# A recommendation tower on 8 cores: 6 gathers without a memset ahead, row numbers made by POOL, second layer of tile 0 split around the last batch, and the gram copied two banks at a time

## The chip, the cores and the metric

The kernel runs on 8 cores of one Trainium2 chip, all with the same program on different samples. The metric is the time of one execution in microseconds (us), that of the slowest core. Engines are called as in the profile: PE (TensorE), DVE (VectorE), ACT (ScalarE), POOL (GpSimd) and SP (SyncE, which only issues DMAs here).

## The reference

```python
e = stack([tbl_f[ids[:, f]] for f in range(27)], axis=1)   # 2048 samples x 27 features x 128
dot = einsum('bnd,bmd->bnm', e, e)                          # 27 x 27 gram matrix of each sample
z = dot[:, iu, ju]                                          # its 351 pairs above the diagonal
h = concatenate([z, dense_ctx], axis=1)                     # 367 columns
h = maximum(h @ W_top1 + b_top1, 0)                         # 512
h = maximum(h @ W_top2 + b_top2, 0)                         # 256
y = h @ W_top3                                              # 1
```

All in float32. Nine tables have 1000 rows, nine have 1250, eight have 12500 and one has 125000.

## The kernel before

**Samples.** Each core has 256 samples, in two tiles (k = 0, 1) of 128. A sample's 27 rows of 128 numbers are wanted turned, with the 128 along the partitions, in `et` (27 columns of each group of 32; the 5 others are zeros, written by a DVE memset, L738).

**Ten small tables by one-hot matmul.** SP loads them whole (L315, L317), in chunks of 128 rows; the first in two halves. They are taken in six units, u = 0 to 3 of two tables each, u = 4 and 5 of one. For a unit PE spreads the ids over the partitions (`spread_ids`, L357), and an engine compares them with the row numbers `rowno`, a small array loaded by SP (L312), into `onehot`. DVE does so for all units but the fifth (`build`, L703); ACT builds the fifth, u = 4, in two parts of 4 chunks (`build_part`: an Abs into `distance`, L597, then a Relu, L600). From the third table on, a table is split into a high and a low half (`make_hi` on ACT, L606; `make_lo` on DVE, L712, which reads two SBUF arrays), and PE multiplies both by the one-hot (`onehot_unit`, L378).

**Seventeen tables by gather.** POOL issues 34 indirect DMAs (L342), 17 for each tile, each of which fetches 128 rows of 512 bytes into one slot of `gath`. Sixteen of a tile's seventeen are four steps of four gathers; a step r holds 16 features of 32 samples. The seventeenth ("wide") holds one feature of all 128 samples. In tile 0 it comes after two steps, in tile 1 first. Between two gathers POOL writes a memset of 320 columns into `spacer` (L339), and waits for it. PE turns a step with four transposes into one bank (`transpose_step`, L389), and ACT copies it to `et` (`move_unit`, L551).

**Gram.** A batch b is 16 samples: four products of a 128 x 128 piece of `et` with 108 of its own columns, into one of four banks (`gram_batch`, L423). Eight batches make a tile; two batches belong to each step of gathers. ACT and DVE copy the diagonal blocks to `gram`, two copies each for every batch (`move_gram`, L559), and a bank is written again after both.

**Tower.** DVE turns `gram` by 32 x 32 blocks (L720, L723); ACT and DVE pick the pairs into `prod` (L571, L576, L581); PE turns these (`turn_pairs`, L438), ACT and DVE copy them out (L641, L764), and PE does the three layers (L441, L477, L488), with bias and relu on ACT (L657) and DVE (L730).

**Order.** Every engine runs a list written by hand. PE's ends so: batches 4 and 5 of tile 1, the transposes of the last step, batches 6 and 7, layer 2 of tile 0 whole, then layer 1 of tile 1 with its `turn_pairs`, layer 2 of tile 1, layer 3 of tile 0, layer 3 of tile 1:

```python
            gram_ready(1, 2)
            gram_batch(1, 4)
            gram_batch(1, 5)
            transpose_step(1, 3)
            gram_ready(1, 3)
            gram_batch(1, 6)
            gram_batch(1, 7)

            pe.wait_ge(weights_loaded, 64)
            layer2(0)
            layer1_last_tile()
            layer2(1)
            layer3(0)
            layer3(1)
```

Of the kernel before, what the change touches and what calls it, by code (L numbers as in the profile page):

```python
# [9 lines left out]
EMB = 128  # L10
# [34 lines left out]
ACT_UNIT = 4  # L45
ACT_CHUNKS = 4
PARTS = CHUNKS[OH_UNITS[ACT_UNIT][0]] // ACT_CHUNKS
RUNS = [[2, 2, 4]] + [{8: [4, 4], 10: [4, 3, 3] if len(OH_UNITS[u]) == 2 else [5, 5]}[CHUNKS[OH_UNITS[u][0]]] for u in range(1, NU)]
# [25 lines left out]
QUADS = (FEATS - NO) // 4  # L74
QUAD_SAMPLES = 32
STEPS = TILE // QUAD_SAMPLES
WIDE = list(range(NO + 4 * QUADS, FEATS))

GATHERS = []
for k in range(TILES):  # L80
    wide = [("wide", k, slot) for slot in WIDE]
    steps = [[("quad", k, r, i) for i in range(QUADS)] for r in range(STEPS)]
    if k == 0:
        GATHERS += steps[0] + steps[1] + wide + steps[2] + steps[3]
    else:
        GATHERS += wide + steps[0] + steps[1] + steps[2] + steps[3]


def gather_rows(number):

    gather = GATHERS[number]
    if gather[0] == "wide":
        return [(gather[1], p, gather[2]) for p in range(TILE)]
    _, k, r, i = gather
    return [(k, QUAD_SAMPLES * r + p % QUAD_SAMPLES, NO + 4 * i + p // QUAD_SAMPLES) for p in range(TILE)]

# [4 lines left out]
FIRST_WARMERS = 9  # L101
LATER_WARMERS = 3
SPACER = 320
BATCHES = TILE // 4 // GRAM_MM
STEP_BATCHES = BATCHES // STEPS
# [29 lines left out]
def build(nc, a):  # L135
# [5 lines left out]
    with ctx:  # L141
# [25 lines left out]
        spacer = sb("spacer", [128, SPACER])  # L167
# [5 lines left out]
        distance = raw_then_products[:, 0:ACT_CHUNKS * PER_CORE].rearrange("p (c s) -> p c s", s=PER_CORE)  # L173
        gath = sb("gath", [TILE, len(GATHERS), EMB])
        et = sb("et", [EMB, TILES, TILE * 32])
# [23 lines left out]
        def raw(t):  # L199
# [4 lines left out]
        p_gram = [pb(f"p_gram{s}") for s in range(GRAM_BANKS)]  # L204
# [13 lines left out]
        rowno_loaded = sem("rowno_loaded")  # L218
# [4 lines left out]
        first_half_loaded = sem("first_half_loaded")  # L223
# [7 lines left out]
        gathered = [sems(f"gathered{k}_", STEPS) for k in range(TILES)]  # L231
# [22 lines left out]
                + WIDES[1] + [("tg", 1, r) for r in range(STEPS)])  # L254
        FIRST_GATHERED = ("tg", 0, 0)
        BEFORE_GRAM = RING.index(("tg", 0, STEPS - 1)) + 1
        BANK_OF = [before_gram[i % 4] if i < BEFORE_GRAM else p_ring[i % 2] for i in range(len(RING))]
        AFTER_BATCH = {3: WIDES[1] + [("tg", 1, 0)], 6: [("tg", 1, 1)]}
# [7 lines left out]
        def builder(u):  # L266

            return "act" if u == ACT_UNIT else "dve"

        def wait_built(eng, u, c):  # L270

            if u == ACT_UNIT:
                eng.wait_ge(built["act"], c // ACT_CHUNKS + 1)
            else:
                before = sum(len(RUNS[v]) for v in range(u) if v != ACT_UNIT)
                ends = list(itertools.accumulate(RUNS[u]))
                eng.wait_ge(built["dve"], before + 1 + sum(end <= c for end in ends))
# [17 lines left out]
        l2_sums = [[p[:, 0:TILE] for p in banks] for banks in (p_ring, (p_a, p_b))]  # L295
# [14 lines left out]
        def _(sp):  # L310
            sp.dma_start(idx_parts[:, :, :], a["ids_gather"]).then_inc(idx_loaded, 16)
            sp.dma_start(rowno[:, :], a["rowno"]).then_inc(rowno_loaded, 16)  # L312
            for half, loaded in enumerate((first_half_loaded, raw_loaded[0])):
                columns = slice(half * CHUNKS[0] * EMB // 2, (half + 1) * CHUNKS[0] * EMB // 2)
                sp.dma_start(raw(0)[:, columns], a["onehot_tbl_0"][:, columns]).then_inc(loaded, 16)  # L315
# [14 lines left out]
        def _(pool):  # L330
            pool.wait_ge(ones_made, 1)
# [14 lines left out]
        def _(pe):  # L346
# [14 lines left out]
            def onehot_unit(u):  # L361
                unit = ("oh", u)
                wait_bank(unit)
                for i, t in enumerate(OH_UNITS[u]):
# [5 lines left out]
                    for p, (table, made, count) in enumerate(passes):  # L370
                        pe.wait_ge(first_half_loaded if t == 0 else made, count)
                        for c in range(CHUNKS[t]):
                            if t == 0 and c == CHUNKS[t] // 2:
                                pe.wait_ge(made, count)
# [7 lines left out]
            def transpose_step(k, r):  # L382
# [3 lines left out]
                pe.wait_ge(gathered[k][r], 16 * QUADS)  # L386
                wait_bank(unit)
                for i in range(QUADS):
                    last = nc.tensor.transpose(bank(unit)[:, i * TILE:(i + 1) * TILE], gath[:, GATHERS.index(("quad", k, r, i)), :], ident[:, :])  # L389
# [16 lines left out]
            def gram_ready(k, r):  # L406

                wait_moved(pe, max([("oh", NU - 1), ("tg", k, r)] + WIDES[k], key=RING.index))
# [17 lines left out]
            def keep_warm(count):  # L426

                for _ in range(count):
                    nc.tensor.matmul(p_gram[1][:, 0:TILE], zeros[:, :], zeros[:, :], start=True, stop=True)
# [15 lines left out]
            def layer1_first_tile():  # L445
# [4 lines left out]
                for m in range(H1 // 128):  # L450
                    for e in ("act", "dve"):
                        pe.wait_ge(gram_moved[e], BATCHES + m + 1)
                    for b in range(NB):
                        layer1_block(0, b, m)

            def layer1_last_tile():

                turn_pairs(1, 0)
                pe.wait_ge(zt_ready["act"], 3)
# [13 lines left out]
            def layer2(k):  # L473
                for c in range(H1 // 128):
                    wait_h1(pe, k, c)
                    for m in range(H2 // 128):
# [15 lines left out]
            keep_warm(FIRST_WARMERS)  # L492
            for u in range(4):
                spread_ids(u)
            keep_warm(LATER_WARMERS)
# [7 lines left out]

            pe.wait_ge(pads_zeroed, 1)
            for b in range(BATCHES):
                if b % STEP_BATCHES == 0:
# [327 lines left out]
```

## Time and profile before

| | |
|---|---|
| median of 3 runs | 79.26 us (79.25 to 79.99) |
| the profiled execution | 79.69 us |
| its span on the slowest core (core 5) | 78.0 us |
| spans of the 8 cores | 75.0 to 78.0 us |
| mean granted TensorE clock of the cores | 0.956 to 1.000 |
| busy: PE / DVE / ACT / POOL | 65.4 / 49.8 / 42.5 / 48.9 us |

The span runs from the first to the last instruction of a core; the profiled execution has 1.69 us around it. Busy time is what an engine's instructions take; PE's matmuls overlap, so that a busy PE is not one at its peak. Times are counted from the start of the span of the core that is named.

### The profile page before, as it was taken

To read this page: it belongs to the slowest core of one execution; us is meant where nothing else is said; L and a number is where in the kernel's file an instruction comes from. 1 tells how busy PE (TensorE), PEld (TensorE's weight loads), DVE (VectorE), ACT (ScalarE), POOL (GpSimd) and SP (SyncE) were. 2 spreads that over 40 slices of the span, in tenths; PEclk is the share of its full clock that TensorE was granted. 3 is DMA by queue.
4 is the path that set the end of the run, shared out by engine and by line. 5 is a ranking of instruction groups with operands and counts; after the bars stand their busy time and mean duration, and the time that the engine had idled before them with its cause. 6 is when DMAs were issued, how large, how long until landed. Compare 5 with 4: busy or idle time off the path is not lost.

```text
span 78.0 us, 1251 instructions; the slowest of 8 cores (75.0 to 78.0 us)
## 1 busy us (share of the span) xinstructions
PE 65.4 (84%) x454; PEld 59.9 (77%) x454; DVE 49.8 (64%) x77; ACT 42.5 (55%) x84; POOL 48.9 (63%) x73
## 2 busy tenths in 40 slices
PE   3999949999989938999989994994799249989990
PEld 3989538879869827999979993993699139969970
DVE  1428999999999999995007763496585301592311
ACT  2400023468399999959276894773483351445330
POOL 5788788887888878979878887888874000000000
PEclk9999999999999996599999999999999995799999
DMA  0769999999999971111122111211112000000000
GB/s 10 35 132 385 317 290 303 282 330 326 308 321 298 324 302 55 36 40 27 34 50 59 38 34 34 63 42 34 34 40 67 2 0 0 0 0 0 0 0 1
DMA packets 4268, 9.07 MB, mean 116 GB/s; under 512 B 1787, under 2 KB 1798, under 8 KB 4262
## 3 DMA queue, kind: packets, MB, share of 16 engines
q1 hardware_dynamic: 3154, 6.75, 27.8%
q0 software_dynamic: 1088, 2.23, 11.1%
q8 instruction: 3, 0.05, 0.3%
q14 instruction: 3, 0.02, 0.1%
q10 hardware_dynamic: 20, 0.01, 0.1%
HBM read 8.99 MB, written 0.00 MB: 115 GB/s over the span
## 4 chain that ended last, share of the span: by engine, by line
POOL 60%; PE 16%; issue 12%; DMA 7%; ACT 2%; DVE 1%; POOLq 0%
POOL gath L342 43%; POOL spacer L339 16%; DMA gath<-in_gather_tbl,idx 5%; PE p_gram L423 5%; PE p_gram L441 4%; DMA idx_parts<-in_ids_gather 2%; PE p_ring L477 2%; ACT et L551 1%; PE p_ring L488 1%; PE p_a L477 1%; PE p_b L477 1%; PE p_ring L389 1%; PE p_a L438 1%; DVE y_sb L793 0%; ACT raw_then_products L641 0%
## 5 line engine op out<-in xcount | busy, mean ns | idle before, releaser
L342 POOL DMA_INDIRECT gath<-in_gather_tbl,idx x34 | 34.7, 1020 | 9.4 <-POOL spacer L339 8.1
L559 DVE COPY raw_then_products<-p_gram 32x108 f32<-32x108 f32 x32 | 11.1, 346 | 15.2 <-PE p_gram L423 12.0
L423 PE MATMUL p_gram<-et 128*128 128x108 f32 x128 | 17.0, 294 | 1.4 <-ACT et L551 1.4
L423 PEld LDWEIGHTS p_gram<-et 128*128 128x128 f32 x128 | 16.4, 209 | 1.9 <-ACT et L551 1.3
L559 ACT COPY raw_then_products<-p_gram 32x108 f32<-32x108 f32 x32 | 10.8, 337 | 6.2 <-PE p_gram L423 5.7
L606 ACT CAST table_hi<-raw_then_products 128x1024 fp32r<-128x1024 f32 (+1 forms) x8 | 8.5, 1089 | 9.6 <-DMA raw_then_products<-in_onehot_tbl 9.6
L339 POOL MEMSET spacer<- 128x320 f32 x33 | 12.5, 379 | 0.0
L551 ACT COPY et<-p_ring 128x512 f32<-128x512 f32 (+1 forms) x10 | 8.8, 950 | 2.7 <-PE p_ring L389 2.7
L712 DVE TENSOR_TENSOR table_lo<-raw_then_products,table_hi 128x1024 fp32r<-128x1024 f32 (+1 forms) x8 | 9.7, 1250 | 0.0
L378 PE MATMUL p_gram<-onehot,table_hi 128*128 128x256 f32 x50 | 8.3, 311 | 1.4 <-DVE onehot L703 1.4
L703 DVE TENSOR_TENSOR onehot<-p_gram,rowno 128x2048 fp32r<-128x2048 f32 x4 | 8.9, 2274 | 0.0
L551 ACT COPY et<-p_gram 128x512 f32<-128x512 f32 (+1 forms) x6 | 5.6, 940 | 6.1 <-PE p_gram L378 3.6
L378 PEld LDWEIGHTS p_gram<-onehot,table_hi 128*128 128x128 f32 x50 | 7.2, 213 | 1.8 <-DVE onehot L703 1.6
L378 PE MATMUL p_gram<-onehot,raw_then_products 128*128 128x256 f32 x32 | 7.6, 387 | 1.2 <-DVE onehot L703 1.2
L378 PE MATMUL p_gram<-onehot,table_lo 128*128 128x256 f32 x50 | 7.9, 306 | 0.4 <-issue 0.4
L378 PEld LDWEIGHTS p_gram<-onehot,raw_then_products 128*128 128x128 f32 x32 | 5.8, 190 | 2.5 <-issue 1.5
L378 PEld LDWEIGHTS p_gram<-onehot,table_lo 128*128 128x128 f32 x50 | 7.2, 213 | 0.6 <-issue 0.6
L389 PE MATMUL p_ring<-ident,gath 128*128 128x128 f32 x28 | 4.4, 280 | 3.8 <-DMA gath<-in_gather_tbl,idx 3.8
L703 DVE TENSOR_TENSOR onehot<-p_b,rowno 128x2048 fp32r<-128x2048 f32 (+1 forms) x4 | 7.4, 1877 | 0.0
L441 PE MATMUL p_gram<-raw_then_products,w 126*128 126x128 f32 x48 | 6.1, 278 | 0.8 <-ACT raw_then_products L641 0.8
L441 PEld LDWEIGHTS p_gram<-raw_then_products,w 126*128 126x128 f32 x48 | 5.7, 192 | 1.2 <-issue 0.6
L389 PEld LDWEIGHTS p_ring<-ident,gath 128*128 128x128 f32 x28 | 3.1, 141 | 4.5 <-DMA gath<-in_gather_tbl,idx 4.3
(59 smaller groups left out, 65.9 us busy)
## 6 DMA issues: line engine op xcount, KB each, us to landing
raw_then_products<-in_onehot_tbl SPq DMA_DIRECT2D x8, 512.0 KB, 7.0
w<-in_w SPq DMA_DIRECT2D x3, 256.0 KB
raw_then_products<-in_onehot_tbl SPq DMA_DIRECT2D x1, 640.0 KB
gath<-in_gather_tbl,idx POOLq DMA_INDIRECT x34
raw_then_products<-in_onehot_tbl SPq DMA_DIRECT2D x2, 256.0 KB
w<-in_w SPq DMA_DIRECT2D x1, 512.0 KB
idx_parts<-in_ids_gather SPq DMA_DIRECT2D x1, 34.0 KB, 1.9
ids_rows<-in_ids_onehot ACTq DMA_DIRECT2D x1, 10.0 KB
```

The lines of the kernel that those rows point to most:

```text
L339: pool.memset(spacer[:, :], 0.0).then_inc(spaced, 1)
L342: pool.indirect_dma_start(gath[:, number, :], None, a["gather_tbl"], bass.IndirectOffsetOnAxis(ap=idx[:, number:number + 1], axis=0)).then ...
L378: last = nc.tensor.matmul(out, table[:, c * EMB:(c + 1) * EMB], chosen.bitcast(fp32) if t < F32_TABLES else chosen, start=(p == 0 and c == ...
L389: last = nc.tensor.transpose(bank(unit)[:, i * TILE:(i + 1) * TILE], gath[:, GATHERS.index(("quad", k, r, i)), :], ident[:, :])
L423: last = nc.tensor.matmul(p_gram[u % GRAM_BANKS][:, q * 4 * FEATS:(q + 1) * 4 * FEATS], stat, mov, start=True, stop=True)
L441: out = nc.tensor.matmul(l1_sums[m], w1[0:K1, b, m * 128:(m + 1) * 128], zt[:, k, b, :], start=(b == 0), stop=(b == NB - 1))
L477: last = nc.tensor.matmul(l2_sums[k][m], w2[:, c, m * 128:(m + 1) * 128], h1[:, k, c, :], start=(c == 0), stop=(c == H1 // 128 - 1))
L551: copy(dst, src).then_inc(ring_moved, 1)
L559: last = copy(dst, src)
L606: nc.scalar.copy(table_hi[t % TABS][:, 0:CHUNKS[t] * EMB], raw(t)).then_inc(hi_made, 1)
L703: nc.vector.tensor_tensor(onehot_chunks(u, c0, run), p_ids[u][:, 0:width].unsqueeze(1).to_broadcast([128, run, width]), rowno[:, column:co ...
L712: nc.vector.tensor_tensor(table_lo[t % TABS][:, 0:width], raw(t), table_hi[t % TABS][:, 0:width].bitcast(fp32), ALU.subtract).then_inc(lo_ ...
```

## The change

- **Gathers.** `SPACERS` gives each gather its memset: none for gathers 0 to 5 (gather 0 had none before), 320 columns for the others as before. Tile 1 has five steps in place of four: three of 32 samples (four gathers each) and two of 16 samples (two gathers each). The number of gathers stays 34, in the same order but for that.
- **Row numbers.** Two POOL iotas of 8 and 10 columns write `rowno` ahead of POOL's first other work; the DMA is gone. The first table is loaded in three parts (2, 2 and 4 chunks). `distance` lies in the last eight slots of `gath`, so gather 26 waits for ACT's last part.
- **One-hots.** ACT builds chunks 4 to 7 of unit 2, as its first work, and chunks 0 to 3 of unit 4. DVE builds the rest. ACT writes the zeros of `et` that DVE's memset wrote. PE's warming matmuls are 4 ahead of `spread_ids(0)` and 6 behind it (9 and 3 before).
- **Gram copies.** One copy takes two banks (216 columns) where both are full; the last two batches of tile 1 are copied alone.
- **Order at the end.** The last step has two gathers and one batch behind it. PE does the first half of layer 2 of tile 0, then batch 7, then the second half; layer 3 of tile 0 stands behind the first `turn_pairs` of tile 1. ACT's relus of these stand ahead of its picks of tile 1.

```diff
+ACT_PARTS = [(2, 4, 2), (2, 6, 2), (4, 0, 4)]
+DVE_RUNS = [(0, 0, 2), (0, 2, 2), (0, 4, 4), (1, 0, 4), (1, 4, 4), (2, 0, 4), (3, 0, 4), (3, 4, 4), (4, 4, 4), (5, 0, 5), (5, 5, 5)]
...
+NARROW = 16
+STEPS = [[(0, 32), (32, 32), (64, 32), (96, 32)], [(0, 32), (32, 32), (64, 32), (96, 16), (112, 16)]]
...
-FIRST_WARMERS = 9
-LATER_WARMERS = 3
-SPACER = 320
+FIRST_PARTS = [2, 4, 8]
+FIRST_WARMERS = 4
+LATER_WARMERS = 6
+SPACERS = [0] * 6 + [320] * (len(GATHERS) - 6)
...
-        l2_sums = [[p[:, 0:TILE] for p in banks] for banks in (p_ring, (p_a, p_b))]
+        l2_sums = [[p[:, 0:TILE] for p in banks] for banks in ((p_ring[1], p_ring[0]), (p_a, p_b))]
...
-            sp.dma_start(rowno[:, :], a["rowno"]).then_inc(rowno_loaded, 16)
...
+            column = 0
+            for c in sorted(set(CHUNKS)):
+                last = pool.iota(rowno[:, column:column + c], pattern=[[1, c]], base=0, channel_multiplier=c, allow_small_or_imprecise_dtypes=True)
+                column += c
+            last.then_inc(rowno_made, 1)
             pool.wait_ge(ones_made, 1)
...
-                if number > 0:
-                    pool.memset(spacer[:, :], 0.0).then_inc(spaced, 1)
-                    pool.wait_ge(spaced, number)
+                if SPACERS[number]:
+                    pool.memset(spacer[:, 0:SPACERS[number]], 0.0).then_inc(spaced, 1)
+                    pool.wait_ge(spaced, sum(columns > 0 for columns in SPACERS[:number + 1]))
+                if number == len(GATHERS) - DISTANCE_SLOTS:
+                    pool.wait_ge(built["act"], len(ACT_PARTS))
...
-            gram_ready(1, 0)
-            gram_batch(1, 0)
-            gram_batch(1, 1)
+            gram_batches(0)
+            transpose_step(1, 1)
+            gram_batches(1)
             turn_pairs(0, 0)
-            gram_ready(1, 1)
-            gram_batch(1, 2)
-            gram_batch(1, 3)
-            transpose_step(1, 2)
+            gram_batches(2, 3)
             turn_pairs(0, 1)
             turn_pairs(0, 2)
             layer1_first_tile()
-            gram_ready(1, 2)
-            gram_batch(1, 4)
-            gram_batch(1, 5)
+            gram_batches(4)
             transpose_step(1, 3)
-            gram_ready(1, 3)
-            gram_batch(1, 6)
-            gram_batch(1, 7)
+            gram_batches(5, 6)
+            transpose_step(1, 4)
+            wait_moved(pe, ("tg", 1, 3))
             pe.wait_ge(weights_loaded, 64)
-            layer2(0)
+            layer2(0, 0)
+            gram_batches(7)
+            layer2(0, 1)
             layer1_last_tile()
-            layer2(1)
-            layer3(0)
+            layer2(1, 0, 1)
             layer3(1)
...
-            eng.wait_ge(gram_filled, u + 1)
+            eng.wait_ge(gram_filled, u + n)
             for j in ((0, 1) if engine == "act" else (2, 3)):
-                src = p_gram[u % GRAM_BANKS][32 * j:32 * j + 32, 0:GRAM_MM * 4 * FEATS].rearrange("p (q c m) -> p q c m", c=4, m=FEATS)[:, :, j, :]
-                dst = gram[32 * j:32 * j + 32, k, :].rearrange("p (m g) -> p g m", m=FEATS)[:, GRAM_MM * b:GRAM_MM * (b + 1), :]
-                last = copy(dst, src)
-            last.then_inc(gram_moved[engine], 1)
+                banks = p_grams[32 * j:32 * j + 32, 512 * s:512 * (s + n)].rearrange("p (b x) -> p b x", b=n)[:, :, 0:GRAM_MM * 4 * FEATS]
+                src = banks.rearrange("p b (q c m) -> p b q c m", c=4, m=FEATS)[:, :, :, j, :]
+                dst = gram[32 * j:32 * j + 32, k, :].rearrange("p (m g) -> p g m", m=FEATS)[:, GRAM_MM * b:GRAM_MM * (b + n), :]
+                last = copy(dst.rearrange("p (b q) m -> p b q m", b=n), src)
+            last.then_inc(gram_moved[engine], n)
...
+            build_part(0)
+            build_part(1)
             make_hi(2)
...
-            for q in range(PARTS // 2):
-                build_part(ACT_UNIT, q)
+            build_part(2)
+            make_hi(8)
             move("tg", 0, 0)
             move("oh", 2)
-            make_hi(8)
+            make_hi(9)
             move("tg", 0, 1)
...
+            def relu2(k, m):
+                act.wait_ge(l2_filled, H2 // 128 * k + m + 1)
+                return relu(h2[:, k, m, :], l2_sums[k][m], b2[:, m:m + 1])
...
+            evacuate(4, 2)
+            evacuate(6, 1)
+            move("tg", 1, 4)
+            act.wait_ge(weights_loaded, 64)
+            relu2(0, 0)
+            evacuate(7, 1)
+            relu2(0, 1).then_inc(h2_ready["act"], 1)
             pick_first(1)
```

## Rows read from the trace of the kernel before

**Rows 1.** Spans and mean granted clock of cores 5 and 6.
```profile
core 5: 78.0 us, clock 0.956
core 6: 75.5 us, clock 1.000
```

**Rows 2.** The chain that ended last, by engine, from the page.
```profile
POOL 60%; PE 16%; issue 12%; DMA 7%; ACT 2%; DVE 1%; POOLq 0%
```

**Rows 3.** POOL of core 5 in order of time: start, duration, instruction, idle time before it.
```profile
1.15 1.31 POOL L332 TENSOR_SCALAR_AFFINE_SELECT row_picker<-ones 10x1280 fp32r<-10x1280 f32 x1 [0.63 <-DVE ones L732]
...
3.19 1.14 POOL L342 DMA_INDIRECT gath<-in_gather_tbl,idx  x1 [0.48 <-DVE idx L735]
4.34 0.39 POOL L339 MEMSET spacer<- 128x320 f32 x1
5.00 0.95 POOL L342 DMA_INDIRECT gath<-in_gather_tbl,idx  x1 [0.27 <-POOL spacer L339]
...
35.00 1.95 POOL L342 DMA_INDIRECT gath<-in_gather_tbl,idx  x1 [0.27 <-POOL spacer L339]
...
58.40 0.95 POOL L342 DMA_INDIRECT gath<-in_gather_tbl,idx  x1 [0.27 <-POOL spacer L339]
```

**Rows 4.** All gathers of core 5: busy, mean ns, idle before them by releaser.
```profile
L342 POOL DMA_INDIRECT gath<-in_gather_tbl,idx x34 | 34.7, 1020 | 9.4 <-POOL spacer L339 8.1
```

**Rows 5.** PE of core 6, 40 to 64 us: what it waited for (total, times, longest).
```profile
PE p_ring L389 <- DMA gath<-in_gather_tbl,idx: 2.7, 3, 1.0
```

**Rows 6.** The end of core 6's chain, in order of time: start, duration.
```profile
58.51 2.87 DMA gath<-in_gather_tbl,idx
...
61.41 0.67 PE p_ring L389 x4
...
62.11 1.02 ACT et L551
...
63.17 2.04 PE p_gram L423 x16
65.21 1.80 PE p_ring L477 x16
...
72.69 0.98 PE p_ring L488 x8
```

**Rows 7.** Two pieces of the same stretch in core 5's chain.
```profile
58.40 3.73 DMA gath<-in_gather_tbl,idx
...
63.93 3.67 PE p_gram L423 x16
```

**Rows 8.** Core 5, 64 to 66 us: after the five busy times, granted clock, DMA share, GB/s.
```profile
64.00:66.00 2.00, 2.00 (x10) 2.00 (x10) 0.00 (x1) 0.00 (x1) 0.00 (x0) 0.50 0.00 0
```

**Rows 9.** Shapes on core 5: gram copy of DVE, half-bank copy of ACT.
```profile
L559 DVE COPY raw_then_products<-p_gram 32x108 f32<-32x108 f32 x32 | 11.1, 346 | 15.2 <-PE p_gram L423 12.0 <-issue 2.9
...
L551 ACT COPY et<-p_gram 128x256 f32<-128x256 f32 x2 | 1.2, 608 | 1.9 <-PE p_gram L378 1.8
```

**Rows 10.** A table's low half on DVE, core 5.
```profile
34.65 1.47 DVE L712 TENSOR_TENSOR table_lo<-raw_then_products,table_hi 128x1280 fp32r<-128x1280 f32 x1
```

**Rows 11.** POOL's DMA queue on core 5 at 0:10, 10:20, 20:30 us: packets, MB, share.
```profile
q0 software_dynamic: 38, 0.09, 6.4%
...
q0 software_dynamic: 203, 0.41, 19.5%
...
q0 software_dynamic: 267, 0.54, 18.1%
```

**Rows 12.** POOL's DMA queue over the whole span, from the page.
```profile
q0 software_dynamic: 1088, 2.23, 11.1%
```

**Rows 13.** DVE and ACT of core 6 between batch 7 and the first pick.
```profile
66.05 1.36 DVE L720 STREAM_TRANSPOSE raw_then_products<-raw_then_products 128x352 f32<-128x352 f32 x3
...
66.63 0.30 ACT L571 COPY prod<-raw_then_products 128x121 f32<-128x121 f32 x1 [0.70 <-DVE raw_then_products L720]
```

**Rows 14.** Core 5's start: DVE's zeros for `et`, and ACT's first real work.
```profile
3.31 1.12 DVE L738 MEMSET et<- 128x1280 f32 x1 [0.21 <-issue]
...
11.24 1.04 ACT L606 CAST table_hi<-raw_then_products 128x1024 fp32r<-128x1024 f32 x1 [8.33 <-DMA raw_then_products<-in_onehot_tbl]
```

More of the change, by code:

```diff
@@ L43 @@
 ONEHOTS = 3
[L45 to L48, printed above, removed]
+ACT_PARTS = [(2, 4, 2), (2, 6, 2), (4, 0, 4)]
+DVE_RUNS = [(0, 0, 2), (0, 2, 2), (0, 4, 4), (1, 0, 4), (1, 4, 4), (2, 0, 4), (3, 0, 4), (3, 4, 4), (4, 4, 4), (5, 0, 5), (5, 5, 5)]
+DISTANCE_SLOTS = 8
 def rowno_column(t):
@@ L81 @@
     wide = [("wide", k, slot) for slot in WIDE]
[L82 to L86, printed above, removed]
+    steps = [[("step", k, r, i) for i in range(NARROW * samples // TILE)] for r, (_, samples) in enumerate(STEPS[k])]
+    early, late = (steps[:2], steps[2:]) if k == 0 else ([], steps)
+    GATHERS += [gather for step in early for gather in step] + wide + [gather for step in late for gather in step]
 def gather_rows(number):
@@ L264, in wait_moved @@
             eng.wait_ge(ring_moved, RING.index(unit) + 1)
-        def builder(u):
-            return "act" if u == ACT_UNIT else "dve"
         def wait_built(eng, u, c):
[L272 to L277, printed above, removed]
+            for engine, pieces in (("act", ACT_PARTS), ("dve", DVE_RUNS)):
+                for place, (unit, c0, n) in enumerate(pieces):
+                    if unit == u and c0 == c:
+                        eng.wait_ge(built[engine], place + 1)
         def onehot_chunk(u, c):
@@ L311, in _ @@
             sp.dma_start(idx_parts[:, :, :], a["ids_gather"]).then_inc(idx_loaded, 16)
-            sp.dma_start(rowno[:, :], a["rowno"]).then_inc(rowno_loaded, 16)
-            for half, loaded in enumerate((first_half_loaded, raw_loaded[0])):
-                columns = slice(half * CHUNKS[0] * EMB // 2, (half + 1) * CHUNKS[0] * EMB // 2)
-                sp.dma_start(raw(0)[:, columns], a["onehot_tbl_0"][:, columns]).then_inc(loaded, 16)
+            for part, (c0, c1) in enumerate(zip([0] + FIRST_PARTS, FIRST_PARTS)):
+                sp.dma_start(raw(0)[:, c0 * EMB:c1 * EMB], a["onehot_tbl_0"][:, c0 * EMB:c1 * EMB]).then_inc(first_parts_loaded[part], 16)
             for t in range(1, NO):
@@ L385, in transpose_step @@
                     pe.wait_ge(ident_made, 1)
-                pe.wait_ge(gathered[k][r], 16 * QUADS)
+                count = NARROW * STEPS[k][r][1] // TILE
+                pe.wait_ge(gathered[k][r], 16 * count)
                 wait_bank(unit)
-                for i in range(QUADS):
-                    last = nc.tensor.transpose(bank(unit)[:, i * TILE:(i + 1) * TILE], gath[:, GATHERS.index(("quad", k, r, i)), :], ident[:, :])
+                for i in range(count):
+                    last = nc.tensor.transpose(bank(unit)[:, i * TILE:(i + 1) * TILE], gath[:, GATHERS.index(("step", k, r, i)), :], ident[:, :])
                 last.then_inc(ring_filled, 1)
@@ L424, in gram_batch, with keep_warm @@
                 last.then_inc(gram_filled, 1)
-            def keep_warm(count):
+            def keep_warm(bank, count):
                 for _ in range(count):
-                    nc.tensor.matmul(p_gram[1][:, 0:TILE], zeros[:, :], zeros[:, :], start=True, stop=True)
+                    nc.tensor.matmul(bank[:, 0:TILE], zeros[:, :], zeros[:, :], start=True, stop=True)
             def turn_pairs(k, b):
@@ L676, in _ @@
             move_turned(1, 2)
-            act.wait_ge(weights_loaded, 64)
-            act.wait_ge(l2_filled, 2)
-            for m in range(H2 // 128):
-                last = relu(h2[:, 0, m, :], l2_sums[0][m], b2[:, m:m + 1])
-            last.then_inc(h2_ready["act"], 1)
             for m in range(H1 // 128):
```

159 lines of the change are left out of this document (81 added, 78 removed).

## Prediction

> **What bounds the kernel now.** I read first the spans of the cores, for how far the slowest stands from an undisturbed one: core 5 takes 78.0 us at a mean granted clock of 0.956, core 6 takes 75.5 at 1.000 [rows 1]. Then the chain that ended last, by engine: 60% of the span is POOL's, PE has 16% [rows 2], though PE is the busiest engine. So I went to POOL in order of time [rows 3]. There the reader is to see one pattern, 33 times: a gather of 0.95 us, a memset of 0.39 that starts as the gather ends, and 0.27 until the next gather starts, 1.60 in all. From the first gather at 3.19 to the last at 58.40 POOL is never free, and it waits for no engine but itself. Last I asked whether PE really needs these gathers: on core 6 it waited for gathers three times, 2.7 us in all [rows 5], and the last of these waits leads into the end. The stretch behind the last gather [rows 6] is: 2.87 until it has landed, 0.67 of transposes, 1.02 of ACT's copy, 2.04 of two batches, 1.80 of layer 2 of tile 0, then the turned pairs and the tower. The bound is thus the issue of the gathers plus what must stand behind the last one. On core 5 the same stretch has a landing of 3.73 and batches of 3.67 [rows 7], these at the lower level of the clock, 0.50 (1.2 GHz) [rows 8]; that is why it is the slowest.
>
> **Spacers.** Gathers 1 to 5 lose memset and wait, 0.39 + 0.27 = 0.65 us each with what the trace rounds away. No gather stands directly behind another in this trace, so the pitch that is left is not shown. Nearest from below is a gather's own 0.95; the first gather, the only one without a memset ahead, took 1.14 [rows 3]. I take 1.0, near the lower row, because the memset starts at the gather's end with no gap. 5 x (1.60 - 1.0) = **-3.0**; with 0.95 it is -3.25, with 1.14 -2.3. A wait between them has no upper end from this row alone; it is a rival below. All later gathers start earlier by that sum, and nothing else holds them: the new wait ahead of gather 26 is for ACT's last part of a one-hot, wanted some 10 us before that gather's turn.
>
> **Holds by DVE.** The gather at 35.00 took 1.95 [rows 3]. It started while DVE ran a low half, 34.65 to 36.12 [rows 10], and ended 0.83 after it. All 34 gathers sum to 34.7 [rows 4], against 34 x 0.95 = 32.3: 2.4 us, of which 0.19 is the first, are such holds, four of them. Their number depends on where gathers fall against eight low halves. The change moves both. I take one hold of 0.3 more, **+0.3**, between -2.2 (none left) and +1.0 (one more like that at 35.00).
>
> **Iotas.** POOL sits idle for 0.63 ahead of the row picker, and 0.48 ahead of gather 0 [rows 3]. Two iotas of 8 and 10 columns: the nearest row is the memset of 320 columns, 0.39; from above the selection of 1280 columns, 1.31. Taken at 0.3 each they fill the first gap: 0. At 1.31 each, gather 0 starts 2 x 1.31 - 0.63 - 0.48 = 1.5 later. Below nothing is impossible, since gather 0 waits for its indices.
>
> **The first 40 us.** DVE loses a memset of 1.12 [rows 14] and half a unit's comparisons, and takes half of another, smaller one; ACT, idle for 8.33 until the third table comes [rows 14], takes the zeros and the first two parts. PE's one-hots and the first tile's gram should start some 3 to 4 us earlier, which is no gain itself: PE waits for gathers then. Cost of this cover gone: a rival.
>
> **Two banks at a time.** Copies of 108 columns take 0.346 [rows 9]. One of 216 lies between 0.346 and 2 x 0.346; ACT's half-bank copy (256 columns, all partitions) takes 0.608 [rows 9], so about 0.5. It saves ACT and DVE some 0.15 each time, and delays the first bank of each pair; PE writes a batch in about 1 us (half of 2.04), and four banks take the delay. Tile 1's last two are single as before. On the path: 0.
>
> **Behind the last gather, core 6.** Two transposes instead of four: 0.33 instead of 0.67, and 0.04 to start. Then PE runs the first half of layer 2 of tile 0 (8 of 16 records, 0.90), beside which ACT copies half a bank (0.61) [rows 9], so that is hidden. Then batch 7, 1.02. From there to the first turned pair nothing changes: the second half of layer 2 (0.90) fits beside the chain through the gram copy (0.7), the block transposes (three in 1.36) and the pick (0.30) [rows 13], which took the same 1.80 as layer 2 did [rows 6]. Old: 0.04 + 0.67 + 0.03 + 1.02 + 0.04 + 2.04 = 3.84 (the last ends when layer 2 starts, 65.21 - 61.37). New: 0.04 + 0.33 + 0.90 + 1.00 = 2.27. **-1.6**. The new wait on ACT: its relu of the second half stands ahead of the pick, and the wait for PE queues gram turning and all of tile 1's tower behind it; at full clock it ends about where the pick becomes free, 1.3 against 1.4 after batch 7. At half clock it costs 0.9.
>
> **Layer 3.** Both tiles' layer 3 stood at the end, 0.98 [rows 6]. Tile 0's half (0.49) moves into ACT's copy of the first turned pair, where PE idled about 0.35: +0.15. At the end tile 1's half must now wait for DVE's relu, about 0.35, which tile 0's had covered: -0.49 + 0.17. Sum **-0.2**.
>
> **The sum.** -3.0 + 0.3 - 1.6 - 0.2 = -4.5. Core 5 pays on top what core 6 does not (clock and landing), and I leave that as it is: some core will pay it. Span 78.0 - 4.5 = 73.5; with the 1.69 around it 75.2 for the profiled execution, which was 79.69 and stood 0.43 over the median. Against the median: 79.26 - 4.5 = **74.8**.
>
> **Rivals.**
>
> *The lead is given back.* POOL's queue moved 38 packets by 10 us, 203 more by 20 and 267 by 30 [rows 11]; a gather is 1088 / 34 = 32 packets [rows 12]. At 10 us five gathers (160) were issued, so about four waited behind the table loads; at 20 us 12 (384 against 241), four and a half. With the change some 14 are issued by 20 us, and six and a half wait. If POOL is held when more than about five wait, the lead of 3.0 is lost while the tables load and only -1.8 of the end stays: 77.5. For it: nothing shows POOL with more than five waiting. Against: no gather is slow for that reason so far, the four holds being DVE's.
>
> *Unspaced gathers wait for each other (slower).* If a gather with no memset ahead is held until the one before has landed, its pitch is the 2.87 to 3.73 from start to landing [rows 6, 7] instead of 1.60: 5 x 1.27 to 5 x 2.13, +6.4 to +10.7, less 1.8 at the end: 83.9 to 88. It decides from a mean pitch of 1.60 + 1.8 / 5 = 1.96 on. For it: gather 0 took 0.19 longer than those behind a memset. Against: with a memset ahead POOL goes on with four gathers unlanded [rows 11].
> The Trainium skill (DMA: Bandwidth & Descriptors, Anatomy of one DMA, SWDGE path) fits a DMA issued by GpSimd with 2.0 us plus its bytes at 436 GB/s. An estimate from it is 2.15 us for 64 KB, so that gathers taken one by one would make 5 x 0.55 = +2.75 here and a time of 80.2, where pitches of 0.95 give 74.6. The page puts most of the 2 us into completion, which overlaps with the next issue; the row of 1.60 between gathers agrees, as it is under 2.15.
>
> *PE becomes the bound.* If the first 40 us give PE nothing, it makes good only the first two of its three waits (1.9 of 2.7 [rows 5]) and has batch 6 to do (1.02) ahead of the last step, which now lands 2.7 earlier. It then comes about 0.9 late: 75.7.
>
> *The clock falls in the tail.* PE waits longer for the last steps than before, its one-hots being early. If the slowest core then runs both halves of layer 2 and batch 7 at 0.50, that is 24 records at twice 0.11, +2.7, where 16 records cost 1.63 so far [rows 6, 7]: +1.1, so 75.9; with the held pick 76.8.
>
> **Chances.** Forecast 0.58, lead given back 0.16, unspaced gathers waiting 0.10 (by either price), PE bound 0.09, clock 0.07. Range: the upper end takes in the lead given back and its uncertainty, 77.9; the lower end is 74.8 less 0.25 (pitch) and 1.4 (fewer holds), 73.2. Outside lie the slower rival and little else. One per cent, 0.8 us, is about what a measurement of this kernel tells from no change. Faster by over 1% is all but the slower rival and part of the lead given back together with a dear iota: 0.86; within 1%: 0.05; slower: 0.09.
>
> **What would show it.** POOL's gathers 1 to 5 at a pitch near 1.0 and gather 6 some 3 us earlier; the last gather at about 55.7 on core 5. The other four holds again beside low halves. Two transposes, eight layer-2 records, batch 7 in that order behind the landing, in about 2.3 us. The row picker not later than 1.3. Layer 3 of tile 0 ahead of tile 1's first layer, and 0.5 at the end. The prediction is wrong if gathers 1 to 5 take 1.6 or more each, if some gather from 6 on is long with no low half beside it, or if PE no longer waits for the last step.

## The result, and the profile after

The changed kernel ran in 76.28 us (median of 4; 75.1, 75.23, 77.32, 82.33) against 79.25 for the kernel before. In two of the four runs one single core was held up, and the ratio leaves those out: 0.949, interval 0.944 to 0.954, which is 75.2 us. The forecast was 74.8 with a range of 73.2 to 77.9.

The spans of two cores and the chain by engine, from the page of the changed kernel (core 1 is its slowest; all eight cores stand at a clock of 1.000 and between 71.6 and 73.1 us; before, 75.0 to 78.0):

```profile
core 0: 73.0 us, clock 1.000
core 1: 73.1 us, clock 1.000
```

```profile
POOL 63%; issue 13%; PE 12%; DMA 6%; DVE 2%; ACT 1%; POOLq 0%; DVEq 0%
```

POOL still makes up most of the chain, to be laid beside [rows 2]. POOL of core 1 in order of time; the columns are those of [rows 3]:

```profile
0.91 0.23 POOL L324 IOTA rowno<- 128x8 f32 x2 [0.40 <-POOLq L837]
1.15 1.31 POOL L328 TENSOR_SCALAR_AFFINE_SELECT row_picker<-ones 10x1280 fp32r<-10x1280 f32 x1
...
3.08 1.14 POOL L340 DMA_INDIRECT gath<-in_gather_tbl,idx  x1 [0.37 <-DVE idx L747]
4.49 0.94 POOL L340 DMA_INDIRECT gath<-in_gather_tbl,idx  x1 [0.27 <-issue]
5.70 0.94 POOL L340 DMA_INDIRECT gath<-in_gather_tbl,idx  x1 [0.27 <-issue]
...
10.94 0.95 POOL L340 DMA_INDIRECT gath<-in_gather_tbl,idx  x1 [0.27 <-POOL spacer L335]
...
34.45 1.95 POOL L340 DMA_INDIRECT gath<-in_gather_tbl,idx  x1 [0.27 <-POOL spacer L335]
...
57.87 0.95 POOL L340 DMA_INDIRECT gath<-in_gather_tbl,idx  x1 [0.27 <-POOL spacer L335]
```

Look at the idle time in brackets. It is 0.27 behind a memset and 0.27 behind a bare gather. The pitch of a bare gather (from one start to the next) is 1.21, and the memset is worth 0.39, not 0.65. From gather 0 to gather 6 it takes 7.86 (9.81 before, on core 5): 1.95 less. On cores 0, 2, 4 and 6 the idle time ahead of a bare gather is 0.30 and the same stretch 8.03 to 8.05, 1.8 less. By the last gather core 1 has kept 1.3 of it (57.87; 59.14 before on the same core), and the mean of the eight cores is 57.4 against 58.9.

The end of core 1's chain, to be laid beside [rows 6, 7]:

```profile
57.87 2.52 DMA gath<-in_gather_tbl,idx
...
60.43 0.44 PE p_ring L389 x2
60.87 0.89 PE p_ring L481 x8
61.76 1.03 PE p_gram L424 x8
...
63.63 0.56 DVE raw_then_products L732
...
64.22 0.31 ACT prod L578
...
64.57 0.33 PE p_a L439
64.90 0.53 PE p_ring L492 x4
...
70.17 0.38 ACT raw_then_products L667
...
70.59 0.61 PE p_ring L492 x4
```

From the landing (60.39) to the end of batch 7 (62.79) it is 2.40 us, 3.84 on core 6 before and 5.47 on core 5. The account between the two slowest cores, 78.0 and 73.1: last gather 0.53 earlier, landing 1.21 shorter (3.73 to 2.52), landing to end of batch 7 3.07 shorter, the rest 0.1 shorter: 4.9. Core 5 before had its batches at half clock [rows 8]; of the 3.07, 1.63 is that clock (3.67 against 2.04).

### The profile page after: what moved, and what is told of

Read it like the earlier page. It is cut to its first block, busy times and chain, and to the rows that moved or that the text cites. A ratio compares the mean times of both kernels' runs of the same rounds, so it can differ in the third digit from the quotient of the medians.

```text
span 73.1 us, 1222 instructions; the slowest of 8 cores (71.6 to 73.1 us)
## 1 busy us (share of the span) xinstructions
PE 63.9 (87%) x450; PEld 58.4 (80%) x450; DVE 45.6 (62%) x62; ACT 44.4 (61%) x73; POOL 48.7 (67%) x70
## 4 chain that ended last, share of the span: by engine, by line
POOL 63%; issue 13%; PE 12%; DMA 6%; DVE 2%; ACT 1%; POOLq 0%; DVEq 0%
POOL gath L340 48%; POOL spacer L335 15%; PE p_gram L442 4%; DMA gath<-in_gather_tbl,idx 4%; DMA idx_parts<-in_ids_gather 3%; PE p_ring L492 2%; PE p_a L481 1%; PE p_gram L424 1%; PE p_ring L481 1%; DVE raw_then_products L566 1%; PE p_b L481 1%; DVE raw_then_products L732 1%; PE p_a L439 1%; PE p_ring L389 1%; ACT raw_then_products L667 1%
## 5 line engine op out<-in xcount | busy, mean ns | idle before, releaser
L340 POOL DMA_INDIRECT gath<-in_gather_tbl,idx x34 | 36.1, 1061 | 9.4 <-POOL spacer L335 5.7
L566 DVE COPY raw_then_products<-p_gram 32x216 f32<-32x216 f32 (+1 forms) x18 | 8.8, 489 | 12.8 <-PE p_gram L424 11.7
L424 PEld LDWEIGHTS p_gram<-et 128*128 128x128 f32 x128 | 14.9, 192 | 0.9 <-issue 0.9
L556 ACT COPY et<-p_ring 128x512 f32<-128x512 f32 (+2 forms) x11 | 9.2, 893 | 5.0 <-PE p_ring L389 4.9
L566 ACT COPY raw_then_products<-p_gram 32x216 f32<-32x216 f32 (+1 forms) x18 | 8.7, 481 | 4.2 <-PE p_gram L424 3.4
L335 POOL MEMSET spacer<- 128x320 f32 x28 | 10.6, 379 | 0.0
L377 PE MATMUL p_gram<-onehot,raw_then_products 128*128 128x256 f32 x32 | 9.0, 451 | 0.0
L377 PEld LDWEIGHTS p_gram<-onehot,raw_then_products 128*128 128x128 f32 x32 | 7.3, 233 | 1.5 <-issue 0.2
L716 DVE TENSOR_TENSOR onehot<-p_gram,rowno 128x2048 fp32r<-128x2048 f32 x3 | 6.8, 2283 | 0.0
L716 DVE TENSOR_TENSOR onehot<-p_a,rowno 128x1024 fp32r<-128x1024 f32 (+1 forms) x4 | 5.8, 1485 | 1.0 <-PE p_a L355 1.0
```

The costliest lines, as they stand in the source:

```text
L335: pool.memset(spacer[:, 0:SPACERS[number]], 0.0).then_inc(spaced, 1)
L340: pool.indirect_dma_start(gath[:, number, :], None, a["gather_tbl"], bass.IndirectOffsetOnAxis(ap=idx[:, number:number + 1], axis=0)).then ...
L377: last = nc.tensor.matmul(out, table[:, c * EMB:(c + 1) * EMB], chosen.bitcast(fp32) if t < F32_TABLES else chosen, start=(p == 0 and c == ...
L424: last = nc.tensor.matmul(p_gram[u % GRAM_BANKS][:, q * 4 * FEATS:(q + 1) * 4 * FEATS], stat, mov, start=True, stop=True)
L556: copy(dst, src).then_inc(ring_moved, 1)
L566: last = copy(dst.rearrange("p (b q) m -> p b q m", b=n), src)
```

## Experiments

Beside the time, which is that of the slowest core, each run has the median of the eight spans in its profile, here called the median core: 75.7 for the kernel before, 72.85 for the changed one. A profile is one execution, and the median core itself scatters: over all executions beside these runs it is 75.5 to 77.2 for the kernel before (23 executions, median 76.05) and 72.4 to 73.1 for the changed one (8, median 72.7). Runs 1 to 4 shared runs of the kernel before at 79.74, runs 5 to 8 at 79.28 (the same chip), runs 9 to 12 at 79.39 (another chip).

### 1. The five memsets back

```diff
-SPACERS = [0] * 6 + [320] * (len(GATHERS) - 6)
+SPACERS = [0] + [320] * (len(GATHERS) - 1)
```

> The changed kernel with the memsets of gathers 1 to 5 put back. If POOL's issue sets the end, their pitch goes from 1.21 back to 1.60, the last gather starts 5 x 0.39 = 1.9 us later, and the time is 75.2 + 1.9 = 77.1 us, a ratio of 0.973 to the kernel before. The rival is that the change gained by PE's clock (1.000 on all cores) and by the order of the end alone: then the time stays at 75.2, a ratio of 0.949.

77.32 us, ratio 0.963 (0.954 to 0.971). Median core 74.8 (74.2 to 74.8 over its four executions, against 72.7 to 73.0 in run 5 on the same chip), gather 6 again 9.8 after gather 0, last gather at 59.2 in the mean of the cores (57.5 in run 5). So the median core moved by 1.2 to 2.1 and the last gather by 1.7: what the pitch says, 1.95, less what the holds take back. The time itself does not show it: run 5 has 77.25, because there one core, not the gathers of all, sets the time.

### 2. No memset at all

```diff
-SPACERS = [0] * 6 + [320] * (len(GATHERS) - 6)
+SPACERS = [0] * len(GATHERS)
```

> The changed kernel with no memset ahead of any gather. If a gather's pitch without one is 1.21 throughout, the last gather starts 28 x 0.39 = 10.9 us earlier, near 47, PE stops waiting for gathers (1.6 us on the slowest core), and the time falls by 1.5 to 3 us to about 73, a ratio of 0.92. The rival is that POOL is held once too many gathers wait behind the table loads: then single gathers grow to several us, not beside a low half of DVE's, and the time is 75.2 or more, a ratio of 0.949 or above.

100.52 us, all six executions between 98.9 and 101.8. Neither expectation: through the table loads POOL's gathers stay at 1.21 to 1.24 on every core. Cores 0 to 3 took 71.0 to 72.4 us; cores 4 to 7, the other die, 91.7 to 97.1, and there gather 26 stood 10 to 15 us for ACT's part of a one-hot, which came late. PE of core 7, in order of time (idle before, in brackets):

```profile
15.37 1.22 PE L377 MATMUL p_gram<-onehot,table_hi 128*128 128x256 f32 x8
18.11 0.28 PE L377 MATMUL p_gram<-onehot,table_lo 128*128 128x256 f32 x1 [1.53 <-issue]
...
29.06 0.37 PE L377 MATMUL p_gram<-onehot,table_lo 128*128 128x256 f32 x1 [2.54 <-issue]
31.97 0.37 PE L377 MATMUL p_gram<-onehot,table_lo 128*128 128x256 f32 x1 [2.54 <-issue]
34.88 0.37 PE L377 MATMUL p_gram<-onehot,table_lo 128*128 128x256 f32 x1 [2.54 <-issue]
...
41.44 1.01 PE L377 MATMUL p_gram<-onehot,table_hi 128*128 128x256 f32 x4 [0.36 <-issue]
```

From 18 to 40 us PE runs one matmul in 1.5 to 2.9 us where eight take 1.1 to 1.2, and "issue" says that it waits for nothing that the profile shows. Its inputs are there: DVE's one-hot was ready at 18.2. PE is not the only one that is held. ACT's copy of the first full bank, core 7, and the same copy on core 1:

```profile
41.53 1.07 ACT L556 COPY et<-p_gram 128x512 f32<-128x512 f32 x1 [27.02 <-remote]
```

```profile
15.08 1.12 ACT L556 COPY et<-p_gram 128x512 f32<-128x512 f32 x1
```

This copy waits only for PE's signal that the bank is full, and PE's matmuls into it end by 15.1 on core 7 too. "remote" means that the profile finds no instruction that gave the signal at that time. On cores 4 to 7 the signal comes at 37.9 to 41.5, on cores 0 to 3 at 15.1 to 18.3. What is held is thus PE's next matmuls and also its signal for those that are done.

### 3. The kernel before with the five memsets off

```diff
-                if number > 0:
+                if number > 5:
                     pool.memset(spacer[:, :], 0.0).then_inc(spaced, 1)
-                    pool.wait_ge(spaced, number)
+                    pool.wait_ge(spaced, number - 5)
```

> The kernel before with the memsets of gathers 1 to 5 taken out and nothing else. If POOL's issue sets the end, the last gather starts about 1.9 us earlier and the time is 79.25 - 1.9 = 77.3, a ratio of 0.976; the dips of the clock stay as they were on some cores. If PE or the clock is what counts, the time stays within 0.5 us of 79.25.

80.07 us beside 79.74: no gain, where 77.3 was expected. The last gather starts at 57.0 in the mean (58.9 before), so POOL did its part; the median core took 75.0 (74.4 to 76.1 over four executions; 75.5 to 76.7 for the kernel before beside it). But seven cores show clocks of 0.956 to 0.978, and on two cores, 5 and 7, PE does not wait for the last step at all: there ACT got the signal for the first full bank at 20.2 and 20.4 us (15.8 to 18.3 on the other six), as in run 2 on a small scale. The lead of the gathers alone is not time; PE has to be there to take it, at full clock.

### 4. Layers 2 and 3 of tile 0 in the old order

```diff
-            layer2(0, 0)
             gram_batches(7)
-            layer2(0, 1)
+            layer2(0, 0, 1)
             layer1_last_tile()
             layer2(1, 0, 1)
+            layer3(0)
             layer3(1)
```

and the relus on ACT behind its picks.

> The changed kernel with layer 2 of tile 0 whole behind batch 7 and layer 3 of tile 0 next to that of tile 1, the relus on ACT where they were; the step of two gathers stays. From rows of the changed kernel: the first half of layer 2 takes 0.9 where the copy of the last step takes 0.6, so it delays batch 7 by 0.3, and undoing it gives 0.3 back, while the end gets 0.3 longer: no change, 75.2, a ratio of 0.949. The rival is that the new order is what shortened the end: then about 76.2, a ratio of 0.96.

76.70 us, ratio 0.961 (0.954 to 0.967); median core 72.8. The changed kernel beside it on this chip (run 5): 77.25 and 73.0. From the landing to the first turned pair core 0 takes 4.23, core 1 of the changed kernel 4.19. The order shows no gain on this stretch, as expected; over all executions the median core is 72.8 to 73.2 here and 72.7 to 73.0 in run 5, so at most half a us.

### 5. The changed kernel again

> The changed kernel as it is, on another chip and beside the next three: about 75.2 us, a ratio of 0.949 within 0.01. It is the reference of the runs that take one part out of it.

77.25 us, ratio 0.972 (0.963 to 0.981), median core 73.0: the median core repeats (72.85), the time does not. Core 7 took 75.1, at 0.977; its PE had issued with gaps of 0.4 and 0.8 with no wait in the profile at 18 to 20 us, ACT got the first bank's signal at 20.8, after 6.0 of waiting, and PE ran at half clock at 32 to 34 us.

### 6. Tile 1's last steps as before

```diff
-STEPS = [[(0, 32), (32, 32), (64, 32), (96, 32)], [(0, 32), (32, 32), (64, 32), (96, 16), (112, 16)]]
+STEPS = [[(0, 32), (32, 32), (64, 32), (96, 32)]] * 2
...
-            gram_batches(4)
+            gram_batches(4, 5)
             transpose_step(1, 3)
-            gram_batches(5, 6)
-            transpose_step(1, 4)
-            wait_moved(pe, ("tg", 1, 3))
             pe.wait_ge(weights_loaded, 64)
             layer2(0, 0)
-            gram_batches(7)
+            gram_batches(6, 7)
```

> The changed kernel with tile 1's last steps as before: four steps of four gathers, the first half of layer 2 of tile 0 behind the last transposes, then batches 6 and 7. If the smaller last step is what shortened the end, the stretch from the last landing to the end of batch 7 grows from 2.4 to about 3.85 us (four transposes, a whole bank to copy, two batches): 1.4 us more than the changed kernel, about 76.6. If the order of layers 2 and 3 did it, no more than 0.3 are lost.

77.45 us, ratio 0.974 (0.968 to 0.980), which is no slower than run 5 with its one late core; median core 75.5 in the profile, 2.5 more than run 5, and 74.4 to 75.5 over the four executions, 1.4 to 2.8 more. On core 5, whose clock stayed at 1.000, the end of the chain reads

```profile
57.76 2.49 DMA gath<-in_gather_tbl,idx
...
60.29 0.67 PE p_ring L389 x4
...
60.99 1.05 ACT et L553
...
62.08 2.05 PE p_gram L424 x16
```

3.88 from landing to the end of the last batch instead of 2.40: these 1.5 are the step's size. The other 1.0 of the profiled median is clock. On six cores PE waits 1.8 to 2.1 us for the last step here, and on five of them the clock falls right behind that wait; in the changed kernel the longest wait of a core was 0.6 to 1.4. Core 0, the two stretches behind that wait (clock third from the end):

```profile
60.00:62.00 2.00, 1.62 (x11) 1.63 (x12) 0.00 (x0) 0.93 (x1) 0.00 (x0) 0.80 0.00 0
62.00:64.00 2.00, 2.00 (x12) 2.00 (x10) 0.00 (x0) 0.46 (x2) 0.00 (x0) 0.50 0.00 0
```

### 7. The low halves in quarters

```diff
+                for piece in range(4):
+                    cols = slice(piece * width // 4, (piece + 1) * width // 4)
+                    last = nc.vector.tensor_tensor(table_lo[t % TABS][:, cols], raw(t)[:, cols], table_hi[t % TABS][:, cols].bitcast(fp32), ALU.subtract)
+                last.then_inc(lo_made, 1)
```

> The changed kernel with each low half written by four DVE instructions of a quarter each in place of one of 1.2 us. If a gather that starts beside a low half is held until that instruction ends, a hold is now at most a quarter of it: the sum of holds falls from 2.1 to 3.7 us a core to under 1, the last gather starts some 2 us earlier, and the time falls by about 1 us below the changed kernel's (PE waited 1.4 to 2 us for gathers on most cores). The rival: the gather is held until DVE's run of such instructions ends, or the holds have another cause; then the long gathers stay where they are and the time too, or it grows by DVE's longer work.

80.57 us, median core 74.3: worse, as the rival has it for some of the gathers. The longest hold grew from 1.0 to 2.3 us, and the sum of a core's holds from 3.0 to 3.7 in the mean. POOL, then DVE, of core 3:

```profile
27.55 3.22 POOL L340 DMA_INDIRECT gath<-in_gather_tbl,idx  x1 [0.27 <-POOL spacer L335]
...
27.19 2.76 DVE L726 TENSOR_TENSOR table_lo<-raw_then_products,table_hi 128x256 fp32r<-128x256 f32 x8
```

The gather ends at 30.77, 0.82 after the whole run of eight low-half instructions (29.95). It did not slip in between two of them. But another on the same core did:

```profile
20.99 1.02 POOL L340 DMA_INDIRECT gath<-in_gather_tbl,idx  x1 [0.27 <-POOL spacer L335]
...
20.10 2.77 DVE L726 TENSOR_TENSOR table_lo<-raw_then_products,table_hi 128x256 fp32r<-128x256 f32 x8 [1.25 <-ACT table_hi L616]
```

It ends at 22.01, before the run does (22.87). Of the 54 gathers that started beside such a run, on all cores, 24 were held to its end, 22 of them later than 25 us; 30 got through earlier, 27 of them before 25 us. Why the late ones are held throughout is not shown.

### 8. No memset from gather 18 on

```diff
+SPACERS = [0] * 6 + [320] * 12 + [0] * (len(GATHERS) - 18)
```

> The changed kernel with no memset either from gather 18 on, which is issued when the tables have all but landed (some 30 us). If the 100 us of the kernel with no memset at all come from gathers that crowd in while tables load, this one has none of it: POOL's pitch after 30 us is 1.21, the last gather starts 16 x 0.39 = 6.2 us earlier, PE no longer waits for gathers, and the time is 1 to 1.6 us below the changed kernel's, about 74. If they come from the missing memsets as such, one die's PE stalls here too and the time is far above 76.

91.18 us (89.8 to 96.6, six runs): the second expectation. Cores 0 to 3 took 70.6 to 72.6, 1 less than in run 5; cores 4 to 7 84.8 to 87.5. The tables have landed by then, so the crowd at the DMA queues is not the cause. Core 5's PE stands still from 42.2 on, picks up shortly before the last gather is issued (51.20), and runs in pieces until 57:

```profile
49.19 2.86 PE L424 MATMUL p_gram<-et 128*128 128x108 f32 x12 [7.03 <-issue]
53.10 0.34 PE L424 MATMUL p_gram<-et 128*128 128x108 f32 x1 [1.05 <-issue]
```

By the program PE waits in that stop of 7 us for a bank, that is for the copies by ACT and DVE, and both of these start at one time, long after PE's batches of tile 0 in these banks (ended by 41.6):

```profile
47.99 1.03 ACT L566 COPY raw_then_products<-p_gram 32x216 f32<-32x216 f32 x2 [8.49 <-remote]
...
47.99 1.05 DVE L566 COPY raw_then_products<-p_gram 32x216 f32<-32x216 f32 x2 [12.45 <-remote]
```

So here too it is PE's signal that came late, and all three engines stood.

### 9. Every bank of the gram copied alone

`move_gram` copies its n banks one after the other, with 108 columns a copy.

> The changed kernel with every bank of the gram copied alone (two copies of 108 columns for one of 216). The prediction put this part at nothing on the path: the median core stays within 0.3 us of the changed kernel's 72.9, and the time within its scatter, 75.1 to 77.5. If the copies in pairs are on the path, the median core moves by 0.5 or more, to either side.

75.07 us (74.95 to 75.16), ratio 0.951 (0.946 to 0.957), median core 72.6. Copies of 216 columns had taken 0.53, of 108 0.35. The pairs are worth nothing on the path. As this part is worth nothing, the run also stands for the changed kernel on the chip of runs 9 to 12.

### 10. The first 40 us as before

`ACT_PARTS` is both halves of unit 4 where they were; DVE builds all of unit 2 and writes the zeros of `et`; 9 and 3 warming matmuls.

> The changed kernel with the first 40 us as before: DVE builds all of unit 2, ACT both halves of unit 4, DVE writes the zeros of et, 9 warming matmuls ahead and 3 behind. The first gram of tile 0, at 38.0 in the changed kernel and 40.0 in the one before, starts about 2 us later. If this part only brings PE earlier to gathers that it must wait for anyway, PE's waits for gathers shrink by that much and the median core stays within 0.5 us of 72.9. If PE had no slack, the median core comes 1 to 2 us later. The low halves stand elsewhere, so the sum of POOL's holds moves too, by up to 1 us.

78.22 us, ratio 0.990 (0.982 to 0.997). The median core is 75.5 in the profile, but the profiled execution took 82.29, with core 5 far behind (80.5); in the three at 78 us it is 73.9 to 74.4. In the profile PE starts the first gram at 41 to 42 us on five cores, 46.3 on core 5, and on the two fastest at 38.3 and 37.6, whose spans are 73.1 and 73.0. Those two still wait for gathers; the other six do not wait for the last step at all, they come too late for it. On core 0 PE waited 2.0 for ACT's last part of a one-hot:

```profile
PE p_gram L377 <- ACT onehot L609: 2.0, 1, 2.0
```

So this part is worth 1.1 to 1.6 us of the median core and 3.1 us of the time once the gathers come earlier (against 72.6 to 72.9 and 75.07 of run 9). Part of that may be the late signals to ACT, which cores 5 and 7 show here as well (19 to 21 us); cores 0 to 3 are late without them.

### 11. Half a memset from gather 18 on

```diff
+SPACERS = [0] * 6 + [320] * 12 + [160] * (len(GATHERS) - 18)
```

> The changed kernel with memsets of 160 columns from gather 18 on, not 320: a pitch of about 1.41. The last gather starts 16 x 0.19 = 3 us earlier, which covers PE's waits for gathers: the undisturbed cores come to about 71.8. If what stalls PE on one die is the pitch of the gathers after 30 us, half the memset brings part of the stall (78 to 88 us); if any memset between them is enough, the time is that of the undisturbed cores, 74 to 76.

86.28 us (84.8 to 89.1, six runs). Cores 0 to 3: 71.6 to 72.5; cores 4 to 7: 76.6 to 83.1. Between none (84.8 to 87.5) and the full memset (72.0 to 75.1 on these four cores in run 5, 72.3 to 73.3 in run 9): it goes by the amount.

### 12. The kernel before with no memset from gather 18 on

```diff
-                if number > 0:
+                if 0 < number < 18:
```

> The kernel before with no memset from gather 18 on and nothing else. If missing memsets alone stall PE, one die's cores stall here as in the changed kernel without them, and the time is above 85. If it takes the changed kernel's PE, which is busier, there is no stall, and the time is that of an earlier last gather: about 77, since PE then waits for none.

90.45 us (89.4 to 92.0, six runs); cores 0 to 3 72.0 to 72.7, cores 4 to 7 86.0 to 87.7. The old kernel does it too, so it is not the changed kernel's busier PE that brings the stall; it is the missing memsets.

## Why the prediction held, and where it did not

**What bounds the kernel** held: POOL's chain to the last gather, and what stands behind it. After the change it still sets the end on all eight cores, which wait 1.4 to 3.3 us for gathers.

**Spacers: the step that failed in size.** Forecast -3.0, measured -1.95 (-1.8 on the four cores with 0.30). "0.39 + 0.27 = 0.65" took the 0.27 for a part of the memset's wait, because the page names the spacer as what ended it. It stands ahead of bare gathers as well. My bound of 1.14 for the pitch left it out; 1.21 lies outside 0.95 to 1.14.

**Unspaced gathers wait for each other** fell: at 1.21 no landing is waited for. The estimate of 2.15 us for one gather at a time, worked out with the fit of the Trainium skill (DMA: Bandwidth & Descriptors, Anatomy of one DMA — SWDGE (gpsimd) path), is not the pitch. The page's remark that completion is most of the fixed cost agrees with 1.21 between issues and 2.5 from start to landing. **The lead is given back** through a full queue fell too: in run 2 POOL was not held with bare gathers all through the table loads.

**Holds by DVE** were sized about right: +0.3 forecast, from 2.6 to 3.0 us in the mean of the cores (each gather over 0.97 us, less 0.95; the first left out). On core 5 they grew by 1.4, above the bound of 1.0, from 2.2 to 3.6: its last gather, forecast at about 55.7, started at 57.8, only 0.6 earlier than before. The row at 34.45 above, 1.95 long, starts beside the low half of DVE

```profile
34.10 1.48 DVE L724 TENSOR_TENSOR table_lo<-raw_then_products,table_hi 128x1280 fp32r<-128x1280 f32 x1
```

and the gather ends 0.82 after it, as at [rows 3, 10]. The Trainium skill (SBUF — State Buffer, Who interferes with whom) has a DVE instruction with two SBUF inputs contend with a GpSimd instruction that reads SBUF. Both kernels' traces agree: of the 81 gathers that start beside a low half in the two profiles, 78 end 0.82 to 0.89 after that instruction, also where a second low half follows at once, and three are not held. Run 7 adds that quarters back to back can hold a gather through all eight of them.

**Iotas** held at nothing: both take 0.23, and the row picker starts at 1.15 as before.

**The first 40 us** was wrong as put. "Should start some 3 to 4 us earlier, which is no gain itself": it was 1.9 in the mean of the cores (39.2 to 37.3), and run 10 shows that without it six of eight cores are too late for the last step, the median core 1.1 to 1.6 us slower and the time 3.1. The rival "PE becomes the bound" had the mechanism, at a price of 0.9 us.

**Two banks** held (run 9). **Behind the last gather**: -1.6 forecast, landing to turned pair from 5.64 on core 6 to 4.19, -1.45. Runs 4 and 6 show that all of it is the smaller last step and none the order of layer 2: its first half (0.89) is longer than the copy that it hides (0.6). ACT's new wait cost nothing, as forecast. **Layer 3**: -0.2 forecast, about 0 measured: from the first turned pair to the copy of y, 6.68 before (core 6), 6.66 after. It saved 0.14 at the end and cost 0.12 behind the turned pair; the relu and the half that waits for it take 0.38 + 0.04 + 0.61, where I had put 0.17 for the wait and 0.49 for the half.

**Core 5's burden** was the assumption that made up for it. "I leave that as it is: some core will pay it": in the profiled run none did. Terms without it: -1.95 + 0.4 - 1.45 + 0 = -3.0, and the median core of the two profiles moved by 2.9 (by 3.3 over all executions; before, seven of the eight cores stood below full clock). The sum of -4.5 was met by luck: the gathers gave 1.05 less than forecast, and core 5's clock and landing, which the forecast left as they were, made up for it. The slowest span fell by 4.9: the clock (1.6) and a landing shorter by 1.2 come on top, less what core 1's holds, 3.7 in all against 2.2 on core 5 before, took back. The clock stayed up with PE's longest wait for gathers at 1.4 or less; it was up to 3.2 before, and run 6 with waits of about 2 brought the half clock back right behind them on five of six cores. That the longer wait is what lets the clock fall is likely from this, not shown; it is no rule, since core 5 of run 6 waited 2.0 and stayed at 1.000.

**What stays open.** Why one die's PE, and its signals to ACT and DVE, are held when the memsets between the gathers go. Shown is that it hangs on the memsets (runs 2, 8, 11, 12), on the same four cores in all 24 executions, from two chips, by their amount, in both kernels, also with the tables landed; in none of the 23 executions of the kernel before beside them did a whole die fall behind. A memset and the pitch always went together, so that it is the closeness of the gathers is likely, not shown. It also takes a long row of them: the last eight of run 2 on core 7, 50 to 60 us and 1.21 apart, bring no more than a wait of 2.3 us for a signal. That PE's instructions are fetched late is unlikely: on cores 4 and 6 of run 2 the one packet of an instruction queue up to 40 us moved at 24 to 28 us, and PE went on one matmul at a time to 39 or 40.

The change itself may pay a little of this. A first bank's signal to ACT marked "remote", at 18.6 to 22.0 us, stands in the profiles of runs 3, 4, 5, 6, 7, 9 and 10, always on core 5, 6 or 7. All seven have the five bare gathers and the memsets behind them. The three profiles with the first memsets in place (the kernel before, runs 1 and 12) have none there; but neither have the first profile of the changed kernel and runs 8 and 11, so it is not settled. It would be why the time of run 5 shows none of the gain that its median core has over run 1.

## What to carry to other kernels

When a wait is named after an instruction that is to go, look for the same gap where that instruction is absent; if the trace has none, keep the gap in the upper bound. In a chain that runs to a last transfer, make the last piece small first; here the order of the work around it was worth next to nothing. And a slower engine's padding may carry load for another: take it away on one stretch at a time and look at all cores, since one die can look better while the other loses 20 us.

## What the runs showed of the hardware

- A long row of gathers without memsets (1.21 us apart) on all cores holds up PE and its signals on cores 4 to 7: one matmul in 1.5 to 2.9 us, the signal of a full bank to ACT at 38 to 41 us in place of 15 to 18, or all of PE, ACT and DVE still for 7 us. The time grows from 75 to 77 us to 91 (late ones bare) and 100 us (all bare), and to 86 with half the memset on the late ones. Cores 0 to 3 gain 1 us at the same time.
- A gather that starts beside a DVE instruction of two SBUF inputs ends 0.82 to 0.89 us after that instruction: up to 1.95 us in place of 0.95. Beside eight short ones back to back it can be held to the end of the last (3.22 us), or get through between them (1.02).
- POOL is idle for 0.27 us (0.30 on some cores) ahead of every gather behind the first, whether a memset or a bare gather stands before it.
